# Layer 3: corner weights as diagonal matrices in the matmul that turns the gathered rows

### What does this kernel compute?

```python
def deform_conv(x, offset, weight):
    ...
    y0 = jnp.floor(py)
    x0 = jnp.floor(px)
    ty = py - y0
    tx = px - x0
    ...
    sampled = gather(y0, x0) * ((1 - ty) * (1 - tx))[:, None] + gather(y0, x0 + 1) * ((1 - ty) * tx)[:, None] + gather(y0 + 1, x0) * (ty * (1 - tx))[:, None] + gather(y0 + 1, x0 + 1) * (ty * tx)[:, None]
    return jnp.einsum('bckhw,ock->bohw', sampled, weight.reshape(weight.shape[0], C, 9))
...
offset1 = conv3x3(x, off1_w, off1_b)
out = deform_conv(x, offset1, dw1)
out = jax.nn.relu(group_norm(out, gn1_s, gn1_b))
offset2 = conv3x3(out, off2_w, off2_b)
out = deform_conv(out, offset2, dw2)
out = jax.nn.relu(group_norm(out, gn2_s, gn2_b))
```

### What was edited?

VectorE no longer touches the gathered rows. It makes, from the same 36 weights of each pixel, 36 diagonal matrices of 128 x 128 (identity times weight) in one of two buffers, and may do so before the rows arrive; it waits until TensorE has read the buffer two tiles before. TensorE waits for the gather itself and multiplies each gathered block with its diagonal matrix, in place of the transpose against the identity. The four corners are summed in PSUM as before.

```diff
--- before.py
+++ after.py
@@ -1201,6 +1201,7 @@
     QUAD = CORNERS * P
     M = ITILES * TAPS
     LEAD_STORES = 2
+    DIAGS = 2
     HALVES = [slice(h * HW // 2, (h + 1) * HW // 2) for h in range(2)]
     with ExitStack() as ctx:
         y = tools.sb(ctx, "y3", [P, B, HW])
@@ -1227,6 +1228,7 @@
         wps = tools.ps(ctx, "weights_ps", [P, 512])[:, 0:TPC * TAPS * CORNERS]
 
         quads = [tools.sb(ctx, "quads", [P, TAPS, QUAD]) for _ in range(TPC)]
+        diag = [tools.sb(ctx, "diagonal", [P, TAPS * CORNERS, P]) for _ in range(DIAGS)]
         turned = [tools.sb(ctx, "sampled_t", [P, 3 * P]) for _ in range(3)]
         tps = [tools.ps(ctx, "sampled_t_ps", [P, 512])[:, 0:3 * P] for _ in range(3)]
         yps = tools.ps(ctx, "mixed_ps", [P, 512])[:, 0:P]
@@ -1384,13 +1386,14 @@
             def tile(j, r, u):
                 T = tile_no(j, r, u)
                 pe.wait_ge(weighted, T + 1)
+                pe.wait_ge(quads_in[u], 16 * TAPS * (chunk_no(j, r) + 1))
                 for g in range(3):
                     pe.wait_ge(turn_saved, 3 * T + g + 1)
                     for k in range(3):
                         for c in range(CORNERS):
-                            mm = pe.matmul(tps[g][:, k * P:(k + 1) * P],
-                                           quads[u][:, 3 * g + k, c * P:(c + 1) * P], ident,
-                                           start=c == 0, stop=c == CORNERS - 1, is_transpose=True)
+                            kc = (3 * g + k) * CORNERS + c
+                            mm = pe.matmul(tps[g][:, k * P:(k + 1) * P], quads[u][:, 3 * g + k, c * P:(c + 1) * P],
+                                           diag[T % DIAGS][:, kc, :], start=c == 0, stop=c == CORNERS - 1)
                     mm.then_inc(turn_done, 1)
                 pe.wait_ge(y_saved, T + 1)
                 for g in range(3):
@@ -1591,10 +1594,11 @@
                     if j or not isinstance(r, int) or r:
                         dve.wait_ge(weighted, T)
                     dve.tensor_copy(wps, weights[j % B][:, bass.ds(r * (TPC * n), TPC * n)]).then_inc(wps_ready, 1)
-                q4 = quads[u].rearrange("p k (j c) -> p (k j) c", c=P)
-                dve.wait_ge(quads_in[u], 16 * TAPS * (chunk_no(j, r) + 1))
                 dve.wait_ge(wps_ready, chunk_no(j, r) + 1)
-                dve.tensor_tensor(q4, bc(wps[:, u * n:(u + 1) * n], P), q4, ALU.mult).then_inc(weighted, 1)
+                if T >= DIAGS:
+                    dve.wait_ge(turn_done, 3 * TPC + 3 * (T - DIAGS) + 3)
+                dve.tensor_tensor(diag[T % DIAGS][:], bc(wps[:, u * n:(u + 1) * n], P),
+                                  ident.unsqueeze(1).to_broadcast([P, n, P]), ALU.mult).then_inc(weighted, 1)
 
             dve.sem_inc(pos_ready, 1)
             sections(dve, norm, prepare, tile, lead, finish, late=True)
```

### Where does the old version spend its time?

The page is one execution under the profiler, slowest core; times in us unless marked ns, Lnnn a source line. Parts: engine busy times, 40 slices in busy tenths (PEclk is TensorE's granted clock), DMA queues, the critical chain, the costliest instruction groups (busy, mean ns, idle before and its releaser), DMA issues.

```text
span 2036.7 us, 24475 instructions
## 1 busy us (share of the span) xinstructions
PE 1406.1 (69%) x7898; PEld 959.4 (47%) x7898; DVE 1181.6 (58%) x1546; ACT 413.8 (20%) x1289; POOL 1034.7 (51%) x947
## 2 busy tenths in 40 slices
PE   5899994998888888144556565556765565665666
PEld 2455552444444444122445464445665554665556
DVE  5577786899999999866332244233334332443333
ACT  2320002233333333220111111111111111111111
POOL 5176671044444444617445566445565555565653
PEclk9899996999999999565777777767777777777778
DMA  4110000011111111155455666555565556565653
GB/s 147 52 33 1 0 0 12 14 45 38 46 47 47 47 47 47 47 151 156 140 166 166 176 182 181 165 147 160 180 178 157 170 167 181 171 201 164 178 163 117
DMA packets 104979, 228.53 MB, mean 112 GB/s; under 512 B 16740, under 2 KB 54372, under 8 KB 104620
## 3 DMA queue, kind: packets, MB, share of 16 engines
q0 software_dynamic: 59328, 191.30, 32.5%
q1 hardware_dynamic: 45548, 35.97, 5.7%
HBM read 205.15 MB, written 22.07 MB: 112 GB/s over the span
## 4 chain that ended last, share of the span: by engine, by line
PE 25%; another core or an unknown queue 13%; issue 11%; POOL 3%; ACT 2%; DVE 1%; DMA 1%; SPq 1%; DVEq 0%; ACTq 0%; POOLq 0%
PE sampled_t_ps L1391 15%; PE mixed_ps L1399 7%; POOL quads L1613 3%; PE off_ps L1373 2%; PE off_x_t_ps L1380 1%; ACT sampled_t L1469 1%; PE off_x_t_ps L1365 1%; SPq L1643 1%; DVE quads L1597 0%; ACT x_chunk L1453 0%; DMA quads<-corners,index 0%; DMA corners<-x_turned 0%; DVE n_stats L151 0%; DMA corners<-zeros 0%
## 5 line engine op out<-in xcount | busy, mean ns | idle before, releaser
L1613 POOL DMA_INDIRECT quads<-corners,index x648 | 622.2, 960 | 509.0 <-PE sampled_t_ps L1391 260.6
L1597 DVE TENSOR_TENSOR quads<-weights_ps,quads 128x4608 f32<-128x4608 f32 x72 | 356.9, 4957 | 427.6 <-DMA quads<-corners,index 416.6
L1391 PE MATMUL sampled_t_ps<-ident,quads 128*128 128x128 f32 x2592 | 402.4, 315 | 142.1 <-issue 141.7
L1391 PEld LDWEIGHTS sampled_t_ps<-ident,quads 128*128 128x128 f32 x2592 | 362.8, 166 | 171.0 <-issue 170.9
L1087 DVE SCALAR_TENSOR_TENSOR run<-score,nc,run 128x512 f32<-128x512 f32 x504 | 348.1, 739 | 27.0 <-PE score L955 20.8
L1399 PE MATMUL mixed_ps<-sampled_t,w_tap 128*128 128x128 f32 x1296 | 208.0, 321 | 109.4 <-issue 56.2
L953 PE MATMUL score<-zh,ch 128*128 (+1 forms) x576 | 220.1, 382 | 51.4 <-DVE run L1087 45.2
L1399 PEld LDWEIGHTS mixed_ps<-sampled_t,w_tap 128*128 128x128 f32 x1296 | 191.5, 231 | 122.4 <-issue 77.3
L954 PE MATMUL score<-zl,ch 128*128 (+1 forms) x576 | 219.1, 380 | 0.0
L955 PE MATMUL score<-zh,cl 128*128 (+1 forms) x576 | 219.1, 380 | 0.0
L659 POOL TENSOR_TENSOR prod_acc<-prod_acc,prod_pool 128x752 f32<-128x752 f32 (+8 forms) x112 | 149.2, 1332 | 98.2 <-DVE prod_pool L632 90.8
(11 more groups left out here) (161 smaller groups left out, 1473.7 us busy)
## 6 DMA issues: line engine op xcount, KB each, us to landing
corners<-x_turned SPq DMA_DIRECT2D x72, 192.0 KB
quads<-corners,index POOLq DMA_INDIRECT x648
corners<-x_turned SPq DMA_DIRECT2D x8, 576.0 KB
codes_t<-in_codes_t SPq DMA_DIRECT2D x8, 512.0 KB, 3.8
codes_n<-in_codes SPq DMA_DIRECT2D x8, 512.0 KB, 3.2
x<-in_x SPq DMA_DIRECT2D x2, 1152.0 KB, 7.1
out<-x SPq DMA_DIRECT2D x4, 576.0 KB
w_tap<-in_w_tap SPq DMA_DIRECT2D x2, 576.0 KB, 4.5
```

Source lines behind the costliest of these rows:

```text
L1391: mm = pe.matmul(tps[g][:, k * P:(k + 1) * P], quads[u][:, 3 * g + k, c * P:(c + 1) * P], ident, start=c == 0, stop=c == CORNERS - 1, is_t ...
L1597: dve.tensor_tensor(q4, bc(wps[:, u * n:(u + 1) * n], P), q4, ALU.mult).then_inc(weighted, 1)
L1613: pool.indirect_dma_start(quads[u][:, k, :], None, table[j].rearrange("n s c -> n (s c)"), bass.IndirectOffsetOnAxis(index[j % B][:, at:at ...
```

### How long did it take before?

| | |
|---|---|
| time, median of 3 (lowest to highest) | 2019.95 us (2015.66 to 2027.48) |
| the profiled execution: time, span | 2038.52 us, 2036.7 us |
| TensorE matmul busy | 1406.1 us (69%), 7898 instructions |
| VectorE busy | 1181.6 us (58%) |
| GpSimd busy | 1034.7 us (51%) |
| mean granted TensorE clock | 0.828 |
| chain that ended last, by engine | TensorE 25%, another core or an unknown queue 13%, issue 11%, GpSimd 3% |

### What was predicted before the run?

TensorE, partly stalled during gathers, was taken to set layer 3's pace. Added matmuls +288 us (up to +402), stalls +100 to 250, returns of 50 to 100 were summed to about +320 us: 2340 us, between 2210 and 2490; slower 0.92.

### Faster or slower?

Run time went up by 2.8%.

The kernel after takes 2086.37 us (median of 10), the kernel before beside it 2025.49 us: ratio 1.028, 95% interval 1.023 to 1.032. The ratio is over the fast executions alone, which leaves out two of the kernel after, at 2100 and 2101 us. The medians lie 60.9 us apart; by the ratio the kernel after is 2.8%, some 56 us, slower, and not 320 us as forecast.

What follows compares the result with a forecast made beforehand.

Steps and rivals of the forecast that it cites:

- +288 us: Layer 3's turning on TensorE: 36 records a tile become 72, 3.98 us becomes about 8.0 us, over 72 tiles.
- the way the forecast leaned: TensorE's granted clock, 0.80 before, with longer bursts: added matmul cost expected nearer +288 us than +402 us.
- TensorE's stalls grow with the number of instructions: Layer 3's chain: TensorE's gaps (issue 23.6%, unknown queue 18.7%) may grow with more matmul records, adding 100 to 250 us.
- VectorE out of the way from gather to TensorE: Layer 3: VectorE's multiply leaves the chain; with earlier transposes this may return 50 to 100 us.
- The way to the other side: TensorE's gaps are slack behind gathers and VectorE; 864 us of tiles, kernel unchanged (chance 0.03) or about 1990 us (faster 0.05).

### Why was the prediction wrong?

- Right: a plain float32 matmul of this shape takes two records at the pace of one transpose's record. 36 transposes of a tile took 3.98 us and 72 records take 8.04 us where they run without a gap, and the busy time of the turning (the matmuls that turn the gathered rows) grew from 402.4 to 667.0 us, +264.6 us, where +288 us were forecast. That the sums lie so close is partly luck: over all tiles the busy time did not double, since the mean record got shorter (315 to 292 ns). The clock went the way the forecast leaned: the granted share over layer 3's tiles rose from 0.76 to 0.89.
- Wrong, the step that failed: the prediction let TensorE's stalls grow with the number of instructions, by 100 to 250 us. They shrank: TensorE's idle time over the span fell by 226.8 us (630.6 to 403.8 us). The sum of +267.0 us busy and -226.8 us idle is the +40.2 us of the profiled spans. (The prediction's terms, +288, +100 to 250 and -50 to -100 us, add up to +288 to +488 us; its +320 us lies near the lower end.)
- Main cause of the outcome: in the kernel before, TensorE lagged while GpSimd issued gathers, and the added matmuls ran in that idle time. GpSimd's gathers came in unbroken runs of two tiles (20 of 43 runs of gathers), in which TensorE went on one to three records at a time and its signals came up to 15.5 us late. With the turning twice as long the gathers come one tile at a time (63 of 63 runs), and the delay of TensorE's signals to ScalarE, summed over all copies, falls from 489 to 323 us. TensorE's idle time over layer 3's tiles falls from 352.6 to 158.3 us, and the part of it that lies where ScalarE waited for a late signal from 259 to 93 us. Changing only the transposes to plain matmuls, with VectorE's multiply left in place, took 2090.71 us against 2086.37 us for the whole change. With GpSimd's gathers replaced by plain DMAs of SyncE in both kernels, the change cost 248 us (1537.69 to 1785.83 us), with prompt signals in both (10 us in sum). That exchange also let the rows come faster; where the plain DMAs were slowed to a tile every 14.02 us, the signals were as prompt, so the slower pace does not make the lag.
- Wrong in its size: VectorE out of the way from gather to TensorE was to return part of 50 to 100 us. With VectorE's diagonals but the old transposes the kernel took 2011.95 us beside 2021.2 us, 9 us.
- The way to the other side that the prediction named (the gaps are slack behind gathers and VectorE; 1990 us or no change) was nearer in time than the forecast, but not in its reason: the gaps weren't waits for rows. In the kernel before, VectorE's multiply had ended before TensorE came to the tile at all 72 tiles, and before the transposes 141.7 of 142.1 us of idle time had no releaser at all. A kernel that does wait for rows looks different: with plain DMAs slowed to a tile every 14.02 us, TensorE waited 266.6 us for VectorE's multiply, at 58 of 72 tiles, and ScalarE never waited more than 1.5 us for the mixed tile.
- How the gaps hang on the gathers: with a quarter of the bytes in each gather the time stayed (2021.94 us beside 2021.2 us), so it is not the traffic. With GpSimd held back so that two tiles' gathers hardly ever follow each other without a pause, idle time without a cause before the transposes fell from 141.7 to 14.7 us, with the same matmuls; the kernel was still slower (2064.96 us), since TensorE then waited 226.7 us for rows.
- The Trainium skill, page "DMA: Bandwidth & Descriptors", section "SWDGE vs HWDGE vs iDMA", says that GpSimd writes the descriptors of its own DMAs into rings in SBUF and that DMAs issued by SyncE don't take that path. The runs agree that the two ways behave differently (489 us of late signals with the one, 10 us with the other); no run here shows whether the rings have a part in it.
- Still open: what in hardware ties TensorE's progress to GpSimd's gathers (no run here parted GpSimd's issuing from the indirect kind of its DMAs, or changed their number), and whether recording the trace has a part in it. Open too is what the change would cost without the lag at GpSimd's own pace. With rows coming every 14.02 us and prompt signals it cost 26 us. At GpSimd's 11.25 us a tile, which no run made with prompt signals, it might cost no more: with SyncE's fast plain DMAs the kernel after took 11.33 us a tile, and (11.33 - 11.25) x 72 is about 6 us (an estimate). So the 248 us are the price only where rows come fast as well.

### What carries over to other kernels?

Idle time that a profile calls "issue" or gives to an unknown queue need not grow with the instruction count: find out when it falls (here during another engine's long runs of gathers) before adding it to a sum, since added work may simply run in it. Count too how often the engine's input came last (here at none of 72 tiles): that tells a lag of its own from a wait for data. A chain of waits that ends on an engine does not show that the engine is at its limit; compare the time at which its last record ends with the time at which the engine waiting for it starts. To price a change of one engine, take the suspected disturber out of both versions and time the pair, once at the old pace of its data and once without that limit.

### What did the runs show of the hardware that was not expected?

- Indirect DMAs issued by GpSimd back to back, one every 1.25 us, go with late signals of TensorE: ScalarE started up to 15.5 us after the last record that it waited for, in the case shown 13.3 us, when the run of gathers had drained. In the kernel after, whose runs hold one tile (11 us), the longest such delay was 6.4 us.
- The bytes hardly matter: 512 instead of 2048 bytes a row left 474 of 489 us of these delays and the time as it was.
- With 648 plain DMAs of 256 KB from SyncE in their place these delays sum up to 10 us, none over 0.04 us, the whole kernel takes 1537.69 us instead of 2025.82 us, and the granted clock of the profiled execution is 0.933 instead of 0.828.
- Float32 transposes run at the higher clock level: over 36 of them in the kernel before (1620.98 to 1624.96 us, 111 ns each) the granted clock was 1.00 (2.4 GHz). With the plain DMAs it was 0.96 from 1070 to 1520 us, where 2021 of TensorE's 3359 records were such transposes and it was busy 87% of the time. In the gap of the kernel before (1598.93 to 1613.87 us), with 1.65 us of matmuls, it was 0.50 (1.2 GHz).
